# A four-layer graph network on one core: setup loads reordered, node-row operations halved, pad tiles not gathered, one root moved

**Trace summary.** How to read it: one execution, slowest core, us unless ns; L and a number is a source line. 1 busy time by engine, 2 the same in 40 slices (tenths; PEclk the granted TensorE clock), 3 DMA queues, 4 the chain that set the end, 5 groups by cost and what they waited for, 6 DMA issues and landing times. The chain is left out here.

```text
span 11637.0 us, 171809 instructions
## 1 busy us (share of the span) xinstructions
PE 6675.9 (57%) x33618; PEld 5236.3 (45%) x33619; DVE 5207.9 (45%) x18753; ACT 1847.8 (16%) x7478; POOL 8063.0 (69%) x8346
## 2 busy tenths in 40 slices
PE   3455555578877775555555444444446565655656
PEld 3455555455555555555555444444433232223533
DVE  4433333377777762222223322222243333336979
ACT  2111111111111111111111000000010000001223
POOL 4777777677777767777775677777767777773055
PEclk7555555577777775555555666666655656565578
DMA  2111111100000010000000111111123333336920
GB/s 74 33 33 33 33 33 33 31 7 7 7 7 7 7 11 13 13 13 13 13 13 14 27 26 26 26 26 26 26 65 104 104 104 104 105 105 196 327 73 14
DMA packets 566275, 560.96 MB, mean 48 GB/s; under 512 B 254309, under 2 KB 332969, under 8 KB 566208
## 3 DMA queue, kind: packets, MB, share of 16 engines
q1 hardware_dynamic: 295258, 379.97, 9.8%
q0 software_dynamic: 264416, 174.74, 9.6%
q10 hardware_dynamic: 6534, 5.48, 0.2%
HBM read 332.32 MB, written 227.19 MB: 48 GB/s over the span
## 5 line engine op out<-in xcount | busy, mean ns | idle before, releaser
L925 POOL DMA_INDIRECT p4msg<-table,p4idx x1568 | 1507.0, 961 | 615.4 <-issue 477.5
L925 POOL DMA_INDIRECT p2msg<-table16b,p2idx x1568 | 1502.7, 958 | 514.1 <-issue 477.6
L925 POOL DMA_INDIRECT p3msg<-table,p3idx x1568 | 1492.7, 952 | 525.7 <-issue 477.5
L925 POOL DMA_INDIRECT p1msg<-table,p1idx x1568 | 1495.3, 954 | 505.2 <-issue 477.4
L1647 POOL DMA_INDIRECT e_msg<-table_q,e_idx x1568 | 1494.1, 953 | 488.8 <-issue 477.5
L1036 PE MATMUL p1acc<-p1msg,p1hot 128*128 x4736 | 1047.4, 389 | 953.6 <-ACT p1msg L947 798.0
L1036 PE MATMUL p3acc<-p3msg,p3hot 128*128 x4736 | 1050.3, 402 | 945.2 <-ACT p3msg L947 945.2
L1036 PE MATMUL p4acc<-p4msg,p4hot 128*128 x4736 | 940.0, 386 | 1071.9 <-ACT p4msg L950 1071.2
L1036 PEld LDWEIGHTS p1acc<-p1msg,p1hot 128*128 128x128 f32 x4736 | 1024.8, 331 | 976.8 <-issue 976.8
L1036 PEld LDWEIGHTS p3acc<-p3msg,p3hot 128*128 128x128 f32 x4736 | 1024.9, 331 | 971.1 <-issue 971.1
L1036 PEld LDWEIGHTS p4acc<-p4msg,p4hot 128*128 128x128 f32 x4736 | 895.2, 294 | 1116.8 <-issue 1116.8
(11 more groups left out here) (472 smaller groups left out, 10376.9 us busy)
## 6 DMA issues: line engine op xcount, KB each, us to landing
node_at_edge<-p1zeros SPq DMA_DIRECT2D x196, 256.0 KB
at_edge<-node_at_edge SPq DMA_DIRECT2D x196, 256.0 KB
messages<-hid SPq DMA_DIRECT2D x196, 256.0 KB, 2.3
segment_matrices<-e_seg SPq DMA_DIRECT2D x196, 256.0 KB, 2.2
f_hid<-messages SPq DMA_DIRECT2D x196, 256.0 KB
f_seg<-segment_matrices SPq DMA_DIRECT2D x196, 256.0 KB, 3.9
prefix<-f_sum SPq DMA_DIRECT2D x196, 256.0 KB, 3.9
p1msg<-table,p1idx POOLq DMA_INDIRECT x1568
```

The costliest lines, as they stand in the source:

```text
L925: nc.gpsimd.indirect_dma_start(msg[:, k, u, 0:gathered], None, table, bass.IndirectOffsetOnAxis(idx[:, k, u:u + 1], 0)).then_inc(gathered_ ...
```

**Timings so far.**

| what | value |
|---|---|
| median of 3 runs | 11640.62 us (11632.36 to 11643.64) |
| profiled execution, its own time | 11638.99 us |
| its span in the profile | 11637.0 us |
| busy share of the span | POOL 69%, PE 57%, DVE 45%, ACT 16% |
| gathers of p1 / p2 / p3 / p4 / edge stage (1568 each) | 954 / 958 / 952 / 961 / 953 ns mean |
| idle time of POOL ahead of those gathers | 505 / 514 / 526 / 615 / 489 us |
| first gather and last gather of p1 | 305.5 and 2277.3 us |
| root of the third node stage (14), first and last start | 6350.6 and 6445.9 us |

**Reference program.**

```python
edge_index = jnp.stack([src, dst])
x = _layernorm(x + L0(x, edge_index, edge_weight, ...))   # three weighted convolutions (64->16->32->64), then a linear layer
x = _layernorm(x + L1(x, edge_index))                      # standard deviation of the messages x[src] at each dst
x = _layernorm(x + L2(x, edge_index, ...))                 # edge MLP with batch norm over all edges, mean at each dst
x = _layernorm(x + L3(edge_index, edge_type_9, x, ...))    # a weight matrix for each of 9 relations, mean at each dst
# a segment sum is jax.ops.segment_sum(rows[src], dst, 12500)
```

**Patch.** The setup's edge-list loads are cut into five parts (96 rows and the rest, for each half, and the short last row) instead of three. The loads of the neighbouring indices `prev_i` and `next_i` go from SP to the head of ACT's queue with a semaphore of their own; X goes from the head of ACT's queue to its end, and is waited for in the second block. In the window stage each operation on 7 groups of columns becomes two, on 4 and 3. In the passes and the edge stage the last batch gathers 3 tiles instead of 8, and the last four batches are unrolled. In the third node stage ACT issues the root of group s-3 before the relu of group s-1.

```diff
+LAST_TILES = -(-(N_EDGES - (NQ - 1) * EB) // P)
...
         def edge_rows(a):
-            return [(lambda t: t[:, 0, :], a[0:QH * EB].rearrange("(q e) -> q e", e=EB)),
-                    (lambda t: t[0:full, 1, :], a[QH * EB:(QH + full) * EB].rearrange("(q e) -> q e", e=EB)),
-                    (lambda t: t[full:full + 1, 1, 0:rest], a[(QH + full) * EB:N_EDGES].rearrange("(q e) -> q e", q=1))]
+            cuts = (0, 96, QH), (0, 96, full)
+            parts = []
+            for h in range(HALVES):
+                for q0, q1 in zip(cuts[h], cuts[h][1:]):
+                    parts.append((lambda t, h=h, q0=q0, q1=q1: t[q0:q1, h, :],
+                                  a[(h * QH + q0) * EB:(h * QH + q1) * EB].rearrange("(q e) -> q e", e=EB)))
+            parts.append((lambda t: t[full:full + 1, 1, 0:rest], a[(QH + full) * EB:N_EDGES].rearrange("(q e) -> q e", q=1)))
+            return parts
+        EDGE_PARTS = 5
...
             def _(sp):
-                sp.wait_ge(s_pad, 4)
-                    sp.dma_start(prev_i[1:QH, 0:1], last[0:QH - 1, EB - 1:EB]).then_inc(s_dst, 16)
...
             def _(act):
-                act.wait_ge(s_dst, 16 * 8)
-                act.wait_ge(s_pad, 2)
-                act.dma_start(X[:, 0:NB - 1, :], ins["x"][0:(NB - 1) * P, :].rearrange("(h l) d -> l h d", l=P)).then_inc(s_rest, 16)
...
+                act.wait_ge(s_pad, 4)
+                    act.dma_start(prev_i[1:QH, 0:1], last[0:QH - 1, EB - 1:EB]).then_inc(s_near, 16)
...
-                act.wait_ge(s_rest, 16 * 8)
-                act.wait_ge(s_wts, 16 * len(loads(w2_raw)))
+                act.dma_start(X[:, 0:NB - 1, :], ins["x"][0:(NB - 1) * P, :].rearrange("(h l) d -> l h d", l=P)).then_inc(s_x, 16)
...
+                act.wait_ge(s_rest, 16 * 2 * EDGE_PARTS)
                 nc.scalar.copy(src_f[:], src_i[:])
...
             def _(dve):
-                dve.wait_ge(s_dst, 16 * 8)
-                link(V.tensor_copy(next_f[:], next_i[:]))
-                link(V.tensor_copy(prev_f[:], prev_i[:]))
+                dve.wait_ge(s_dst, 16 * EDGE_PARTS)
                 V.tensor_copy(dst_f[:], dst_i[:]).then_inc(s_dstwin, 1)
...
+                dve.wait_ge(s_near, 16 * 5)
+                link(V.tensor_copy(next_f[:], next_i[:]))
+                link(V.tensor_copy(prev_f[:], prev_i[:]))
                 link(TT(link_q[:], dst_f[:, :, 0], prev_f[:], ALU.is_equal))
...
+                act.wait_ge(s_x, 32)
                 def step(g, i, k, first):
...
                     dve.wait_ge(w_got[k], (i + 1) * (16 * GROUP))
-                    TT(cmp[:], window[:, k, :, 0:P], nodes, ALU.is_equal).then_inc(w_chain, 1)
-                    dve.wait_ge(w_chain, g * 3 + 1)
...
+                    parts = (0, 4), (4, GROUP)
+                    for a, z in parts:
+                        nodes = node_f[:, bass.ds(g * GROUP + a, z - a)][:, :, None].to_broadcast([P, z - a, P])
+                        TT(cmp[:, a:z, :], window[:, k, a:z, 0:P], nodes, ALU.is_equal).then_inc(w_chain, 1)
+                    for n, (a, z) in enumerate(parts):
...
+                        dve.wait_ge(w_chain, g * 6 + n + 1)
+                        TT(window[:, k, a:z, P:2 * P], cmp[:, a:z, :], window[:, k, a:z, P:2 * P], ALU.mult).then_inc(w_chain, 1)
+                        TT(window[:, k, a:z, 0:P], window[:, k, a:z, 0:P], nodes, ALU.is_le).then_inc(w_chain, 1)
+                    for n, (a, z) in enumerate(parts):
+                        dve.wait_ge(w_chain, g * 6 + 2 * n + 4)
+                        V.reduce_sum(upto[:, bass.ds(g * GROUP + a, z - a)], window[:, k, a:z, 0:P], AX.X)
+                        last = V.reduce_sum(deg[:, bass.ds(g * GROUP + a, z - a)], window[:, k, a:z, P:2 * P], AX.X)
+                    last.then_inc(w_taken, 1)
...
+        def over_batches_but_last(engine, work):
+            skewed(engine, [(0, work)], first_at=SLOTS, total=NQ - SLOTS, unrolled=SLOTS)
+            for n in range(NQ - SLOTS, NQ):
+                work(n, n // SLOTS, n % SLOTS, False)
+
+        def tiles_gathered(n):
+            return LAST_TILES if isinstance(n, int) and n == NQ - 1 else QT
...
-                            for u in range(QT):
+                            for u in range(tiles_gathered(n)):
                                 nc.gpsimd.indirect_dma_start(
...
-                        skewed(pool, [(0, gather)], first_at=SLOTS, total=NQ, unrolled=SLOTS)
+                        over_batches_but_last(pool, gather)
...
-                            act.wait_ge(gathered_rows[k], (i + 1) * (16 * QT))
+                            act.wait_ge(gathered_rows[k], i * (16 * QT) + 16 * tiles_gathered(n))
...
-                        skewed(act, [(0, batch)], first_at=SLOTS, total=NQ, unrolled=SLOTS)
+                        over_batches_but_last(act, batch)
...
-                    skewed(act, [(0, take_turned), (1, relu), (3, root_of)])
+                    skewed(act, [(0, take_turned), (3, root_of), (1, relu)])
...
-                            for u in range(QT):
+                            for u in range(LAST_TILES if final and k == SLOTS - 1 else QT):
                                 nc.gpsimd.indirect_dma_start(msg[:, k, u, :], None, table_q,
...
-                    with pool.Fori(1, iters) as i:
+                    with pool.Fori(1, iters - 1) as i:
                         step(i, False)
+                    step(iters - 1, False, True)
```

More of the change, by code:

```diff
@@ L252, in gnn_kernel @@
         iota_items = sb(edges_ctx, "iota_items", [P, NI], i32)
+        s_x = sem(edges_ctx, "s_x")
         full = N_EDGES // EB - QH
@@ L284, in gnn_kernel @@
         s_dst = sem(inner, "s_dst")
+        s_near = sem(inner, "s_near")
         s_ew = sem(inner, "s_ew")
@@ L359, in _ @@
                     sp.dma_start(part(dst_i), a).then_inc(s_dst, 16)
-                sp.wait_ge(s_pad, 4)
-                last = ins["dst"][0:(2 * QH - 1) * EB].rearrange("(q e) -> q e", e=EB)
-                with nc.allow_non_contiguous_dma(reason="one index per batch"):
-                    sp.dma_start(prev_i[1:QH, 0:1], last[0:QH - 1, EB - 1:EB]).then_inc(s_dst, 16)
[L365 to L368, removed]
                 sp.wait_ge(s_pad, 5)
@@ L392, in _ @@
             def _(act):
-                act.wait_ge(s_dst, 16 * 8)
-                act.wait_ge(s_pad, 2)
-                act.dma_start(X[:, 0:NB - 1, :], ins["x"][0:(NB - 1) * P, :].rearrange("(h l) d -> l h d", l=P)).then_inc(s_rest, 16)
-                act.dma_start(X[0:N_NODES - (NB - 1) * P, NB - 1, :], ins["x"][(NB - 1) * P:N_NODES, :]).then_inc(s_rest, 16)
+                act.wait_ge(s_pad, 4)
+                last = ins["dst"][0:(2 * QH - 1) * EB].rearrange("(q e) -> q e", e=EB)
+                with nc.allow_non_contiguous_dma(reason="one index per batch"):
+                    act.dma_start(prev_i[1:QH, 0:1], last[0:QH - 1, EB - 1:EB]).then_inc(s_near, 16)
+                    act.dma_start(prev_i[0:QH, 1:2], last[QH - 1:2 * QH - 1, EB - 1:EB]).then_inc(s_near, 16)
+                    act.dma_start(next_i[0:QH, 0:1], last[1:QH + 1, 0:1]).then_inc(s_near, 16)
+                    act.dma_start(next_i[0:QH - 2, 1:2], last[QH + 1:2 * QH - 1, 0:1]).then_inc(s_near, 16)
+                    act.dma_start(next_i[QH - 2:QH - 1, 1:2], ins["dst"][(2 * QH - 1) * EB:(2 * QH - 1) * EB + 1][None, :]).then_inc(s_near, 16)
                 act.wait_ge(s_pad, 7)
@@ L404, in _ @@
                     act.dma_start(a, b).then_inc(s_wts, 16)
-                act.wait_ge(s_rest, 16 * 8)
-                act.wait_ge(s_wts, 16 * len(loads(w2_raw)))
+                act.dma_start(X[:, 0:NB - 1, :], ins["x"][0:(NB - 1) * P, :].rearrange("(h l) d -> l h d", l=P)).then_inc(s_x, 16)
+                act.dma_start(X[0:N_NODES - (NB - 1) * P, NB - 1, :], ins["x"][(NB - 1) * P:N_NODES, :]).then_inc(s_x, 16)
+                act.wait_ge(s_rest, 16 * 2 * EDGE_PARTS)
                 nc.scalar.copy(src_f[:], src_i[:])
@@ L471, in _ @@
                 link(TT(same[:, :, 1:EB], dst_f[:, :, 1:EB], dst_f[:, :, 0:EB - 1], ALU.is_equal))
-                dve.wait_ge(s_ew, 48)
+                dve.wait_ge(s_ew, 16 * EDGE_PARTS)
                 link(V.tensor_tensor_scan(running_w[:].rearrange("q h e -> q (h e)"), same[:].rearrange("q h e -> q (h e)"),
                                           ew_f[:].rearrange("q h e -> q (h e)"), 0.0, ALU.mult, ALU.add))
+                dve.wait_ge(s_near, 16 * 5)
+                link(V.tensor_copy(next_f[:], next_i[:]))
+                link(V.tensor_copy(prev_f[:], prev_i[:]))
                 link(TT(link_q[:], dst_f[:, :, 0], prev_f[:], ALU.is_equal))
@@ L719, in step @@
                     dve.wait_ge(w_got[k], (i + 1) * (16 * GROUP))
-                    nodes = node_f[:, bass.ds(g * GROUP, GROUP)][:, :, None].to_broadcast([P, GROUP, P])
-                    TT(cmp[:], window[:, k, :, 0:P], nodes, ALU.is_equal).then_inc(w_chain, 1)
-                    dve.wait_ge(w_chain, g * 3 + 1)
```

(12 more changed lines are left out.)

**Effect.** The changed kernel takes 11518.11 us (median of 4 runs, 11510.59 to 11526.65), the kernel before 11637.03 us beside it. The profiled execution has a span of 11524.9 us against 11637.0, 112.1 us less.

A forecast was written before the change was run, and what follows sets the result against it. Four gather passes and one edge stage paced by GpSimd take most of the span, loops left alone. Setup 14, windows 3, pad tiles 19 and third node stage 24 sum to 60 us off 11640.6: 11580 us, range 11557 to 11606.

The forecast's parts named there:

- the setup's term: Setup before ACT's casts: ACT's queue starts about 20 us earlier but also issues neighbour indices and waits in X's issue; 14 us gained.
- Blaming X and the order: Setup: ACT's casts start at 99.64 us because weights queue behind X, whose 30.81 us issue starts after the neighbour indices land.
- The window stage: Node windows, paced by GpSimd: halved VectorE operations may shorten holds of gathers but add fixed cost; 3 us gained for 14 groups.
- The feared opposite: Node windows: doubled VectorE operations hold all seven gathers by 0.88 us, 86 us over 14 groups; about 11670 us, slower 0.03.
- The pad tiles: Ends of four passes and edge stage: five fewer gathers each, about 4 us per pass, edge up to 6; 19 us gained.
- The third node stage: Third node stage: root issued first cuts VectorE's 30.1 us wait to about 0.45 us a group; 24 us gained.

**Why the prediction was too cautious: the setup was mis-sized.**

**The main cause is the shape of the edge-list loads, worth 51 to 57 us, which the prediction did not price.** In the kernel before, each of the four edge lists came in loads of 98 rows, 97 rows and one short row. While only a 97-row load was moving, the transfers ran at 26 GB/s with a DMA share of 0.06, one of 16 engines, so each such load takes about 15 us (an estimate: 388 KB at 26 GB/s), and four of them shared that path. The Trainium skill (DMA: Bandwidth & Descriptors, section on why a DMA increments its semaphore by 16 and not by 1) says that a transfer is spread over the largest number of engines up to 16 that divides the size of the slowest dimension on both of its sides, here the row count: one for 97, 14 for 98, 16 for 96. The traces agree for 97 rows: share 0.06 while such a load ran alone, and from 4 to 12 us 0.94 to 0.96 in the changed kernel, which has none. No run singles out the 14.

Two runs isolate it. With the loads in three parts again and everything else changed, the second block, which starts when the whole setup has ended, started at 98.2 us instead of 47.4, and the kernel's lead over the kernel before shrank by 57 us. With only the 97-row load cut, into 96 and 1, the second block started at 47.8. A third run gives the shape's worth under the old order of issue: with the loads in five parts it started at 48.5 us, against 105.5 in the kernel before, 57 us.

**The step that failed is the setup's term, 14 us, measured 58.1.** The prediction said that ACT's queue "starts about 20 us earlier, but also issues the neighbour indices (about 13 us) and still stands in X's issue before the casts". These two figures leave 7 us, and it gave no row for the other 7. It took the issue times of the kernel before for the price of those transfers. They were time spent standing behind the slow loads. After the change the five neighbour loads took 2.2 us to issue (13 before), `src` and `edge_type` together 3.4 us (18 before), the weights 8.6 (20 before), X's longer part 16.4 (30.8 before). With the old order put back and the loads in five parts they were about as short (X's longer part 15.0, `src` and `edge_type` 3.3), so the order did not make them so. That ACT's casts still wait for X's issue came true: it ended at 40.09 us, and ACT went on at 40.12. The prediction explained the late start of X by the wait for the neighbour indices and asked no further; from 12 to 20 us of that wait the trace of the kernel before has a DMA share of 0.06 with every engine idle.

**Blaming X and the order was wrong as well.** With X back at the head of ACT's queue, the neighbour indices back on SP, and the loads in five parts, the second block started at 48.5 us: the whole reordering was worth 1.1 us there. With the loads in three parts it was worth 7.2 us (105.45 to 98.21).

**The window stage: right mechanism, size off.** The forecast of 3 us was for VectorE operations holding up GpSimd's gathers for less time when halved. The stage gained 9.7 us, and with the operations on 7 groups put back it took 200.3 us instead of 190.3. In one group the two held gathers took 1.53 + 1.82 us with the whole operations and 1.10 + 1.37 us with the halved ones, 0.9 us less. Eleven of the 14 groups have such a pair in either kernel, which makes the 10 us. The Trainium skill (SBUF — State Buffer, section on SBUF's two separate sides) says that a VectorE operation with two SBUF inputs and a GpSimd operation that reads SBUF exclude each other for a whole instruction. The trace agrees: held gathers ended 0.82 to 0.83 us after the end of the one operation that they met, and a gather during a reduction took 0.95 us. The feared opposite, that smaller operations would hold up all seven gathers of a group, did not come: still two per group are held.

**The pad tiles: the sum was near, the parts uneven.** Forecast 19 us in all. The prediction read at the end of p1 that PE, still busy with the batch before, would begin the last batch only 4 us earlier although GpSimd saves 6.2 us of gathers, and took 4 us for every pass. From the first gather of the last batch to the next stage, the time fell by 4.1 us in p1 (29.1 to 25.0), 5.5 in p3 (30.9 to 25.4), 7.4 in p4 (28.5 to 21.1) and 5.4 in the edge stage (26.5 to 21.1), and rose by 0.3 in p2 (30.3 to 30.6): 22.1 us in all. The traces show why the passes differ: in the kernel before PE stood idle ahead of the last batch for 3.96 us in p1, 5.52 in p3 and 6.85 in p4, and each pass gained about its own gap. In p2 PE also counts keys between these matmuls, it ran on without such a gap, and nothing was left to gain. So p1's figure was right for p1 alone, and that the sum came near is partly luck. The bodies of the passes gave about 4 us back (22.1 gained in the tails, 18.4 over the whole stretches). p1's mean gather was 956 ns after against 954 before, 3 us of these; whether that is chance was not tested. No run put the eight gathers of the last batch back, so all this is read from the two traces.

**The third node stage: right.** Forecast 24 us, measured 26.4. The prediction said that VectorE's wait for the root, issued behind the relu, would shrink to 0.45 us a group. It fell from 30.1 to 3.8 us, 0.27 us a group, and these 26.3 us are the stage's gain. It was read from the two traces alone.

**What to carry to other kernels.**

Look at the number of rows of every plain load before its bytes: cutting one odd row off the 97-row load of each edge list was worth about half of the whole gain here. When all engines idle and the DMA share stands at 0.06, look for a transfer on one of 16 engines, and do not take the long issue times of what is queued behind it for their own price: here they fell from 33.21 to 1.63 us when the slow loads were gone. Where VectorE and GpSimd's gathers run side by side, try smaller two-input operations on VectorE: here two held gathers of a group took 0.9 us less.

**What the runs showed of the hardware.**

- While a 97-row load of 4 KB rows (388 KB) moved alone, the rate was 26 GB/s; from 4 to 16 us it was 240 to 260 GB/s with the loads cut at 96 rows, and 234 to 251 with 98 rows in one load and only the 97 cut.
- With slow loads in flight, later loads took long to issue on both sequencers: on ACT the three loads of `edge_type` took 33.21 us, and five loads of the same bytes 1.63 us without slow loads; on SP the three of the edge weights took 27.97 us, and the five 1.60 us.
- A gather on GpSimd that started during a two-input VectorE operation (0.68 to 1.09 us long) ended 0.82 to 0.83 us after that operation's end in three gathers compared, and took up to 1.83 us; one that started during a one-input reduction of 0.68 us took 0.95 us, as most others did.
